# Two-layer cross-attention: three places a unit for weighting and projections in place of five, and one ring of five PSUM banks

### What does this kernel compute?

```python
def layer0(x, ctx, mask):                       # x (8, 56, 512), ctx (8, 1500, 512)
    Q = (x @ Wq.T + bq).reshape(B, L, NH, HD)
    K = (ctx @ Wk.T + bk).reshape(B, Vn, NH, HD)
    V = (ctx @ Wv.T + bv).reshape(B, Vn, NH, HD)
    scores = einsum('blhd,bvhd->bhlv', Q, K) / sqrt(HD)
    attn = softmax(where(mask, scores, -inf), axis=-1)
    h = x + einsum('bhlv,bvhd->blhd', attn, V).reshape(B, L, H) @ Wo.T + bo
    return layernorm(h) * ln_g + ln_b

def layer1(h, ctx, mask):
    z = layernorm(h) * ln_gamma + ln_beta
    Q = split_heads(z @ Wq.T); K = split_heads(ctx); V = split_heads(ctx)
    scores = einsum('bhsd,bhtd->bhst', Q, K) * HD ** -0.5
    probs = softmax(where(mask, scores, -inf), axis=-1)
    return h + einsum('bhst,bhtd->bhsd', probs, V).reshape(B, S, H) @ Wout.T
```

### Which lines change?

In `plain`, groups 1 and 3 have an empty list. Behind group 2 and behind group 4 stand a round, the weighting of two groups, the stint of projections if there is one, and another round; behind group 5 only the third stint. So the scores of groups 1 and 2, and of 3 and 4, follow each other. The parameter `held` moves a round to behind group 3, or to behind groups 3 and 5, where the next unit's keys come late. The two sets of PSUM banks become one ring of five, `work_ps`, which scores and jobs take in the order of the program; `take_bank` waits for whoever had the bank five users earlier.

```diff
-SC = 3
+WORK = 5
...
-def plain(one=(), two=(), three=(), **at):
-
-    groups = [list(OPEN)]
-    for g in range(1, G):
-        stint = {1: one, 3: two, 5: three}.get(g, ())
-        groups.append((list(stint) or ["weigh"]) + ["R"] * (g < G - 1) + list(at.get(f"g{g}", ())))
-    return groups
+def plain(one=(), two=(), three=(), held=0, **at):
+
+    groups = [list(OPEN), [], ["R"] * (held < 1) + ["weigh", *one, "R"], ["R"] * (held > 0),
+              ["R"] * (held < 2) + ["weigh", *two, "R"], ["R"] * (held > 1) + list(three)]
+    return [tokens + list(at.get(f"g{g}", ())) for g, tokens in enumerate(groups)]
...
-    return [((0, 0, 0), [["spread", "R"]] + plain(("R", K(4, 0), K(5, 0)), (), (K(6, 0),))[1:]),
-            ((0, 1, 0), plain((K(7, 0), K(8, 0)), (), (K(9, 0),))),
-            ((0, 2, 0), plain((K(10, 0), K(11, 0)), g3=("q0",), g4=("split", "split"), g5=("split", "split"))),
+    return [((0, 0, 0), [["spread", "R"], ["R"]] + plain((K(4, 0), K(5, 0)), (), (K(6, 0),), held=1)[2:]),
+            ((0, 1, 0), plain((K(7, 0), K(8, 0)), (), (K(9, 0),), held=1)),
+            ((0, 2, 0), plain((K(10, 0), K(11, 0)), held=1, g3=("q0",), g4=("split", "split"), g5=("split", "split"))),
...
-            ((1, 2, b), plain((), (("out", 1, b - 1),) if b else (), (), g3=(("add", 1, b - 1),) if b else (), g4=("split",))),
+            ((1, 2, b), plain((), (("out", 1, b - 1),) if b else (), (), g4=((("add", 1, b - 1),) if b else ()) + ("split",))),
...
-                              ("z", V(5, d), "Q1", V(6, d)), g1=("split", ("add", 0, c), LN[0]), g2=(LN[1],), g3=(LN[2],))),
+                              ("z", V(5, d), "Q1", V(6, d)), held=2, g2=("split", ("add", 0, c), LN[0]), g3=(LN[1],), g4=(LN[2],))),
...
-            ((0, 2, c), plain((K(10, c), K(11, c)))),
-            ((0, 3, c), plain((), (("out", 1, b - 1),), g3=(("add", 1, b - 1),))),
-            ((1, 1, b), plain((), (("out", 0, c),), g3=(("add", 0, c), LN[0]), g4=(LN[1],), g5=(LN[2],))),
-            ((1, 2, b), plain((), ("z",), ("Q1",))),
+            ((0, 2, c), plain((K(10, c), K(11, c)), held=1)),
+            ((0, 3, c), plain((), (("out", 1, b - 1),), g4=(("add", 1, b - 1),))),
+            ((1, 1, b), plain((), (("out", 0, c),), g4=(("add", 0, c), LN[0]), g5=(LN[1],))),
+            ((1, 2, b), plain((), ("z",), ("Q1",), g0=(LN[2],))),
...
     def slot(self, key):
-        return self.where[key] % 2
+        return self.place[key] % WORK
...
-        n = self.where[key] - 2
-        return self.jobs[n] if n >= 0 else None
+        n = self.place[key] - WORK
+        return self.users[n] if n >= 0 else None
...
-        sc_ps = [psum(f"sc_ps{n}", [P, 512]) for n in range(SC)]
-        job_ps = [psum(f"job_ps{n}", [P, 512]) for n in range(2)]
+        work_ps = [psum(f"work_ps{n}", [P, 512]) for n in range(WORK)]
...
-                if (old := banks.before(key)) is not None:
+                old = banks.before(key)
+                if old is not None and old[0] == "score":
+                    pe.wait_ge(s_exp, old[1] + 1)
+                elif old is not None:
                     pe.wait_ge(free[banks.reader(old)], banks.freed(old))
-                return job_ps[banks.slot(key)]
+                return work_ps[banks.slot(key)]
...
-                if passes[0] == 0 and n + RG > SC:
-                    pe.wait_ge(s_exp, n + RG - SC)
+                tiles = [take_bank(("score", n + h)) if passes[0] == 0 else work_ps[banks.slot(("score", n + h))] for h in range(RG)]
```

### Where does the old version spend its time?

The page is one execution under the profiler, slowest core; times in us unless marked ns, Lnnn a source line. Parts: engine busy times, 40 slices in busy tenths (PEclk is TensorE's granted clock), DMA queues, the critical chain, the costliest instruction groups (busy, mean ns, idle before and its releaser), DMA issues.

```text
span 1484.6 us, 42586 instructions
## 1 busy us (share of the span) xinstructions
PE 1418.8 (96%) x18048; PEld 1132.1 (76%) x18048; DVE 880.3 (59%) x2292; ACT 588.2 (40%) x1194; POOL 678.1 (46%) x662
## 2 busy tenths in 40 slices
PE   5998999999999999999999999999999999999897
PEld 3777777877887778877888778887788777887775
DVE  5156536686366654667546773567636676457673
ACT  2234423453344433445234443344434443344343
POOL 0325224662356533564345633466334563256575
PEclk9999999999999999999999999999999999999999
DMA  9654432344514553236623466133441445221420
GB/s 348 212 191 174 173 126 84 122 157 149 182 64 150 172 196 126 84 131 216 215 79 115 136 202 237 57 123 128 168 151 64 147 140 197 77 64 58 138 67 28
DMA packets 117289, 209.66 MB, mean 141 GB/s; under 512 B 9724, under 2 KB 90492, under 8 KB 116508
## 3 DMA queue, kind: packets, MB, share of 16 engines
q1 hardware_dynamic: 116988, 206.60, 40.5%
q10 hardware_dynamic: 112, 0.34, 0.1%
HBM read 153.96 MB, written 76.57 MB: 155 GB/s over the span
## 4 chain that ended last, share of the span: by engine, by line
PE 81%; DVE 10%; DMA 4%; issue 3%; ACT 1%; POOL 0%; POOLq 0%; SPq 0%; ACTq 0%; DVEq 0%
PE sc_ps L747 19%; PE job_ps L670 18%; PE job_ps L683 17%; PE pv_ps L768 10%; PE max_ps L707 9%; DVE max_ps L989 5%; PE job_ps L783 4%; PE job_ps L795 2%; PE job_ps L813 2%; DVE recip L1010 2%; DMA max_keys<-mask_rows 1%; DVE xt_lo L976 1%; DMA wk_lo<-weights 1%; DVE chunk_max L989 1%; DMA weights<-in_Wk0T_dram 1%
## 5 line engine op out<-in xcount | busy, mean ns | idle before, releaser
L989 DVE CUSTOM_DVE_ANT_0 max_ps<-max_ps,bias_row 112x500 f32<-112x500 f32 x768 | 507.3, 701 | 302.1 <-PE max_ps L707 301.4
L1212 POOL TENSOR_TENSOR acc<-acc,probs 125x448 f32<-125x448 f32 x384 | 444.9, 1181 | 225.8 <-ACT probs L948 225.8
L948 ACT ACTIVATE probs<-sc_ps 125x448 f32<-125x448 f32 x768 | 380.6, 542 | 412.4 <-PE sc_ps L747 276.8
L1212 POOL TENSOR_TENSOR acc<-probs 125x448 f32<-125x448 f32 x128 | 144.7, 1151 | 374.0 <-ACT probs L948 374.0
L747 PE MATMUL sc_ps<-max_rows,max_keys 64*125 64x224 f32 x1536 | 226.8, 270 | 12.1 <-DVE max_rows L1001 9.4
L768 PE MATMUL pv_ps<-probs,vals 125*32 125x112 f32 x6144 | 206.0, 265 | 0.6 <-ACT probs L948 0.5
L747 PEld LDWEIGHTS sc_ps<-max_rows,max_keys 64*125 64x125 f32 x1536 | 171.3, 186 | 17.8 <-DVE max_rows L1001 10.2
L683 PE MATMUL job_ps<-wv_hi,xt_hi 128*125 128x512 f32 x384 | 159.0, 414 | 9.8 <-ACT vals L900 7.6
L768 PEld LDWEIGHTS pv_ps<-probs,vals 125*32 125x32 f32 x6144 | 139.4, 110 | 32.3 <-issue 1.0
L670 PE MATMUL job_ps<-xt_hi,wk_hi 128*128 128x500 f32 x384 | 156.8, 408 | 3.1 <-DVE xt_lo L976 3.1
L683 PE MATMUL job_ps<-wv_lo,xt_hi 128*125 128x512 f32 x384 | 152.1, 396 | 0.0
(11 more groups left out here) (92 smaller groups left out, 2271.4 us busy)
## 6 DMA issues: line engine op xcount, KB each, us to landing
vals<-in_ctx_dram SPq DMA_DIRECT2D x32, 750.0 KB
context_turned<-in_ctxT_dram SPq DMA_DIRECT2D x7, 3000.0 KB, 18.5
mem_hi<-context_hi SPq DMA_DIRECT2D x28, 750.0 KB, 6.8
xt_lo<-context_turned SPq DMA_DIRECT2D x21, 1000.0 KB, 5.2
context_hi<-xt_hi SPq DMA_DIRECT2D x21, 1000.0 KB, 4.6
context_lo<-xt_lo SPq DMA_DIRECT2D x21, 1000.0 KB, 7.5
mem_lo<-context_lo SPq DMA_DIRECT2D x27, 750.0 KB, 4.4
wo<-in_Wo0T_dram SPq DMA_DIRECT2D x8, 1024.0 KB, 9.7
```

Source lines behind the costliest of these rows:

```text
L948: nc.scalar.activation(tile_of(n).rearrange("p j c -> p (j c)"), sc_ps[n % SC][0:TP, 0:W], ACT.Exp).then_inc(s_exp, 1)
L989: nc.vector.tensor_tensor_reduce(out=bank, in0=bank, in1=bias_row[:, layer, c * CW:(c + 1) * CW], scale=1.0, scalar=FLOOR, op0=ALU.add, op ...
L1212: nc.gpsimd.tensor_tensor(acc[0:TP, h, :], first, probs[0:TP, n % RING * W:(n % RING + 1) * W], ALU.add).then_inc(s_acc, 1)
```

### How long did it take before?

| what | value |
|---|---|
| time, median of 3 runs | 1489.32 us (1486.14 to 1490.82) |
| the profiled execution: its own time, span | 1486.52 us, 1484.6 us |
| TensorE busy | 1418.8 us (96%) |
| VectorE, ScalarE, GpSimd busy | 880.3 (59%), 588.2 (40%), 678.1 us (46%) |
| granted TensorE clock, mean | 0.99 |
| chain that ended last | TensorE 81%, VectorE 10%, DMA 4%, issue 3% |
| TensorE waited for VectorE's row maxima (L707 for L989) | 12.2 us, 50 times |
| TensorE waited for max_rows (L747 for L1001) | 9.4 us, 8 times |
| TensorE waited for max_cols (L713 for L993) | 7.7 us, 20 times |
| TensorE's scores waited for ScalarE's exponentials | 0.9 us, 3 times |

### What was predicted before the run?

TensorE, busy for 96% of the span, was taken to bound the kernel. Saving 25 us on operand shape changes and adding 31 us through uneven round spacing gave +6 us, partly hidden: 1493 us, range 1477 to 1507.

### Did it help?

The edit cost 3.7% of the run time.

The changed kernel takes 1545.84 us (median of four runs; 1535.32 to 1549.64) against 1489.01 us, the median of four runs of the kernel before: a ratio of 1.0372, with a 95% interval of 1.0317 to 1.0428. It is 57 us slower, where 1493 us was forecast and the range ended at 1507.

The account below looks back on a forecast made before the run.

Parts of the forecast that it names:

- the three cases: Outcome against the kernel before: faster 0.33, same 0.22, slower 0.45.
- The sum: Whole kernel: 25 us saved on operand shape changes, 31 us added by uneven round spacing, +6 us, partly hidden.
- The five banks cost nothing: PSUM banks: no cost, since a score's exponential ends long before its bank comes round.
- The changes of operand shape: TensorE, between scores, weighting and projections: about 215 changes fewer at 0.115 us each, 25 us saved.
- The spacing of the rounds: Row-maximum rounds with only 32 weighting matmuls between: 1.3 us apart, where VectorE is through after 1.88 us.
- one place without a projection: Some 50 places: half, after the division, absorb 0.23 us each, 6 us; others lose about 0.3 us net, 8 us.
- The units that hold rounds back: Ten units with scores alone between rounds, 1.2 us apart: lose about 1.2 us each, 12 us.
- Twenty units reach the turn too early: Twenty units without a last projection reach the unit's end 0.25 us too early, 5 us.
- the list of what the new spacing adds, +31 us: Rounds after the change: 6 and 8 us at places without projection, 12 us held-back rounds, 5 us early turns.

### Why was the prediction wrong?

The forecast was 1493 us in a range of 1477 to 1507; the kernel took 1545.8. It came out slower, the likeliest of the three cases (0.45), but by 57 us and not by 4. The sum did not hold the main cause. The direction does not hang on it alone, as with that cause taken away the kernel still took 1525.06 us.

**The main cause, which the sum did not have.** In one unit of each of six turns, two pieces of VectorE's work, a split of the next context and the splitting of the next queries, stayed behind group 1 when the row-maximum round that stood ahead of them moved to group 2, and two value projections, which had kept TensorE busy meanwhile, moved from behind group 3 to behind group 4. VectorE takes its work in order. So the first round of group 2 waited behind 3.8 us of other work, after a division of about 1.6 us, and TensorE stood for 4.49 us at the second. These units went from 21.1 to 28.9 us (26.9 us in the first turn); six of them make 45 of the 63 us by which the profiled span grew. It was shown from both sides: with the two pieces moved behind group 2 the units' excess fell from 45.2 to 7.9 us, and the kernel before, with these two entries put ahead of its round and nothing else changed, got 29 us slower (1515.75 against 1486.58 us). That the moved projections take part is read from the traces: with that unit's rounds put back behind groups 1 to 4 and the projections left behind group 4, TensorE still waited 1.2 to 3.2 us and the kernel took 1532.15 us. The forecast looked at VectorE only for rounds and the division; the entry `g1=("split", "q0")` stands in the kernel, in a list whose round had gone, and the sum had no term for it.

**The clock, which the sum did not have either.** While TensorE stood those 4.5 us its granted clock went from 2.4 to 1.2 GHz, and the 5 us of work behind the wait ran at 0.50. Over the span the time at half clock went from 30 to 99 us (0.990 of 1484.6 us and 0.968 of 1547.8 us, worked out), which is up to 35 us of lost time, and about 29 us by the part in which TensorE was at work (83.5 against 25.7 us). The changed kernel's own runs show the same: 1549.64 us at a clock of 0.968, 1535.32 us at 0.978. The Trainium skill, "TensorE: Matmul & The Clock Gate", in "HAM oscillation — how this bites in real kernels", tells of a kernel whose waits throttle the array again and again, and counts the loss as the throttled time times one half. This case agrees within a microsecond: the long wait of 4.5 us; behind it 5.0 us of work at half clock, which lose 2.5 us; and at the start of the unit, ahead of the wait, 3.4 us at half clock, which lose 1.7 us. That makes 8.7 us, and the unit lost 7.8 us, with some changes of operand shape saved.

**"The five banks cost nothing": true, but they earn, and that was missed.** With the ring of five alone the kernel took 1468.78 us, 18 us less than before (ratio 0.9888). A single 7.6 us wait of a value projection for its bank at the start was in the waits of the kernel before and was not read. With the ring alone TensorE also worked 12.5 us less at half clock, worth about 6 us, an estimate. The rest is not pinned down; the one place compared, the first score behind a weighting and a round, came 0.09 us sooner (0.31 against 0.40 us).

**The changes of operand shape: right mechanism, too large a term.** The forecast had 0.115 us for each of some 215 changes between scores, weighting and projections, 25 us. In the order of the matmuls the traces have 198 changes fewer (626 against 824). In the units that are full of projections, two changes fewer, each fell by 0.54 us, but the ring alone gives 0.37 of it. That leaves 0.17 us for two changes, 0.08 us each. By that the 198 changes are worth about 16 us, an estimate. TensorE's busy time says much the same: with the part at half clock counted as half, it is 1396.1 us with the ring alone and 1381.2 us in the changed kernel, 15 us less.

**The spacing of the rounds: the time right, the price too small.** VectorE was to be through 1.88 us after a round begins; with only 32 weighting matmuls between two rounds, the second's last matmul started 1.85 us after the first began. Three kinds of unit have one place without a projection; by the forecast's prices they save three changes (0.35 us) and lose 0.3 us, and they came out even: +0.7 us in eighteen of them together. That agreement is luck, as the ring alone takes 2.8 us off these eighteen. The new places cost them 3.5 us, 0.19 us each, and with three changes saved at 0.08 us the spacing costs some 0.4 us, an estimate. The units that hold rounds back were to lose 1.2 us each; five of six lost 1.4 to 2.2 us (7.7 us in all six, as the sixth had been slow in the kernel before), and against the ring alone the six lose 1.5 us each.

**"Twenty units reach the turn too early": present, and larger.** The turn is the small matmul at the end of a unit that brings the next unit's maxima into rows. TensorE's wait for them went from 7.7 to 15.3 us over 20 times. The six units (1, 2, b), layer 1 with its third set of heads, have such a wait at each end, and they took 9.0 us more, for which the sum had a quarter of a microsecond each. In the one read, TensorE waited 0.90, 0.31 and 0.96 us at its start (0.19 and 1.02 us in the kernel before), and 3.4 us at half clock followed, as in five of the six. At its end it waited 0.90 us and then 0.46 us more, behind a residual addition, which the change had moved from group 3 to group 4, and a split. Behind that come the 3.4 us at half clock at the start of the next unit.

So the step that failed is the list of what the new spacing adds, +31 us. It took VectorE as busy with rounds and the division alone, and put the other work in that engine's order at nothing, though each unit's lists name it. In its place the runs showed one wait of 4.1 to 4.5 us in each turn, and the half clock behind it. Moving both pieces behind group 2 did not give 45 us back in the whole kernel, only 21: in five of six turns the next unit then waited 1.0 to 2.3 us for a mask load. That load now fell into a stretch where the DMA engines were full (share 1.03, against 0.46 with the ring alone), which was read and not tested. Between that kernel and the ring alone 56 us remain, 60 us by the profiled spans. Of these 22 us lie in the units behind the changed one, 13 in the units (1, 2, b), 9 in the changed units themselves and 8 in the last eleven. How much is due to each short wait, and how much to the clock that follows it, was not separated.

### What carries over to other kernels?

When a change moves one kind of work along a list, write out the order of each in-order engine before and after, unit by unit, and look for what now stands ahead of the moved piece, and for what used to run beside it; here the loss hid in an entry that the diff does not touch. Price a single long wait of TensorE by its length and by the half clock behind it. Try the parts of a change alone: here the buffer ring was worth 18 us and the reordering that it was made for cost 77.

### What did the runs show of the hardware?

The same VectorE instruction took very different times with GpSimd's work beside it. The cast of 128x224 took 0.27 us in two units of one kernel, where it began in a gap of GpSimd's adding, and 1.20 us in others; in the trace of the changed kernel it took 1.20 us in all six turns, each time with GpSimd busy for the whole of it, and 0.28 us at the start with GpSimd idle. With the splitting of the queries moved behind a round, it took 0.27 to 0.29 us in all six turns. So part of the 3.8 us of work that held the round up was itself work slowed beside GpSimd. The Trainium skill, "GPSIMD Engine Reference", in "Specifications", says that GpSimd shares its interfaces to SBUF with VectorE, and that they contend where VectorE runs in a two-port mode or has two SBUF inputs. The traces agree in direction: the split, with two inputs in SBUF, took 0.67 to 1.66 us for one shape, and in the trace of the changed kernel never over 0.68 us with GpSimd idle, while the row maximum, with one input in PSUM, stayed at 0.67 to 0.72 us. GpSimd's work beside it did not always slow the split: some took 0.67 us with GpSimd busy throughout.
